# An order table with one phase per engine in a four-layer graph network, an own transfer for the residual's tokens, and a whole-state copy moved to ScalarE

**Profiler page.** One profiled execution on the slowest core, in us unless ns is written; L12 is line 12 of the kernel. 1 busy time (PEld: TensorE's weight loads), 2 busy tenths in 40 slices (PEclk: granted clock), 3 DMA queues, 4 the chain that ended last, 5 costly groups with the idle time before them and its releaser, 6 DMA issues.

```text
span 1552.8 us, 30305 instructions
## 1 busy us (share of the span) xinstructions
PE 1446.0 (93%) x11725; PEld 1235.8 (80%) x11725; DVE 1070.1 (69%) x2423; ACT 914.1 (59%) x1664; POOL 445.9 (29%) x421
## 2 busy tenths in 40 slices
PE   7889999999999999999999999999999999999764
PEld 6678787888888888888888888888888888888653
DVE  4455767777686777768677776867777686777562
ACT  4545566665666656576665657666565666655432
POOL 4122222413232241323224032322404233240411
PEclk9999999999999999999999999999999999999785
DMA  4000000000000000000000000000000000000000
GB/s 148 1 15 1 15 1 1 28 1 28 1 27 0 0 27 0 27 0 27 0 0 27 0 27 0 27 0 0 27 0 27 0 27 0 0 14 1 14 15 14
DMA packets 20891, 22.03 MB, mean 14 GB/s; under 512 B 1552, under 2 KB 19728, under 8 KB 20848
## 3 DMA queue, kind: packets, MB, share of 16 engines
q1 hardware_dynamic: 20224, 21.04, 4.2%
q0 software_dynamic: 624, 0.40, 0.1%
HBM read 13.05 MB, written 8.39 MB: 14 GB/s over the span
## 4 chain that ended last, share of the span: by engine, by line
PE 88%; DVE 6%; ACT 3%; issue 3%; POOL 1%; DMA 0%; SPq 0%; DVEq 0%; ACTq 0%; POOLq 0%
PE psA L501 42%; PE psB L501 8%; PE psA L541 6%; PE psC L516 6%; PE psB L516 5%; PE psA L592 3%; PE psC L602 2%; PE psB L602 2%; PE psB L658 2%; PE psB L722 2%; PE psC L767 2%; PE psB L712 2%; PE psC L501 2%; PE psB L701 1%; DVE h_tok L1093 1%
## 5 line engine op out<-in xcount | busy, mean ns | idle before, releaser
L370 POOL TENSOR_TENSOR hl<-tr,hh 128x512 fp32r<-128x512 f32 x96 | 122.6, 1297 | 497.9 <-ACT hh L853 497.9
L841 ACT COPY tz<-psA 128x512 f32<-128x512 f32 x96 | 56.3, 587 | 121.9 <-PE psA L501 120.6
L1063 DVE SCALAR_TENSOR_TENSOR tr<-tr,h 128x512 f32<-128x512 f32 x96 | 66.2, 691 | 83.7 <-ACT tr L849 82.7
L1058 DVE TENSOR_TENSOR al<-psA,ah 128x512 fp32r<-128x512 f32 x96 | 62.2, 685 | 73.5 <-ACT ah L836 73.2
L864 ACT ACTIVATE th<-psA,bias_h 128x512 f32<-128x512 f32 x96 | 64.4, 687 | 80.8 <-PE psA L501 80.8
L849 ACT ACTIVATE tr<-psA,bias_r 128x512 f32<-128x512 f32 x96 | 65.5, 685 | 50.4 <-PE psA L501 49.3
L1126 DVE TENSOR_TENSOR yTl<-psB,yTh 128x512 fp32r<-128x512 f32 x64 | 41.2, 686 | 74.2 <-ACT yTh L901 74.2
L882 ACT ACTIVATE y<-pre,ln_nbC,ln_rsC 128x256 f32<-128x256 f32 x128 | 66.4, 590 | 43.1 <-POOL ln_nbC L381 43.1
L1069 DVE TENSOR_TENSOR tz<-psA,tz 128x512 f32<-128x512 f32 x96 | 66.4, 691 | 36.4 <-PE psA L501 36.2
L1078 DVE SCALAR_TENSOR_TENSOR th<-tz,th 128x512 f32<-128x512 f32 x96 | 80.0, 833 | 10.0
L1075 DVE TENSOR_TENSOR th<-th,h 128x512 f32<-128x512 f32 x96 | 68.2, 710 | 27.0 <-ACT th L864 27.0
(11 more groups left out here) (242 smaller groups left out, 4612.3 us busy)
## 6 DMA issues: line engine op xcount, KB each, us to landing
x_in<-in_x_dram SPq DMA_DIRECT2D x16, 512.0 KB, 4.1
out_dram<-y SPq DMA_DIRECT2D x16, 512.0 KB, 3.0
probs<-in_L_gnn_w_w_dram SPq DMA_DIRECT2D x2, 512.0 KB, 6.0
y<-in_L_gnn_w_qkv_dram SPq DMA_DIRECT2D x2, 384.0 KB, 10.1
probsT<-in_L_gnn_u_w_dram SPq DMA_DIRECT2D x2, 256.0 KB, 6.5
probsT<-in_L_gnn_w_w_dram SPq DMA_DIRECT2D x1, 512.0 KB, 8.1
pre<-in_L_gnn_Wv_dram SPq DMA_DIRECT2D x1, 256.0 KB, 8.6
pre<-in_L_gnn_Wq_dram SPq DMA_DIRECT2D x1, 256.0 KB, 8.0
```

The source lines that it names most:

```text
L370: nc.gpsimd.tensor_tensor(rhl[:, f, :], rh[:, f, :], rhh[:, f, :].bitcast(F32), ALU.subtract).then_inc(rhl_ready.s, 1)
L1063: nc.vector.scalar_tensor_tensor(out=rh[:, f, :], in0=tr[:, f, :], scalar=1.0, in1=h[:, f, :], op0=ALU.add, op1=ALU.mult).then_inc(rh_read ...
```

**Timings so far.**

| | before |
|---|---|
| median of 3 runs | 1555.44 us |
| profiled execution: its time / its span | 1554.62 us / 1552.8 us |
| TensorE (PE) busy | 1446.0 us, 93% of the span |
| VectorE (DVE) busy | 1070.1 us, 69% |
| ScalarE (ACT) busy | 914.1 us, 59% |
| GpSimd (POOL) busy | 445.9 us, 29% |
| chain that ended last | PE 88%, DVE 6%, ACT 3% |
| mean granted TensorE clock | 0.974 of full speed |

**Task.**

```python
# A: gated network, three steps
for _ in range(3):
    a = adj @ h                                   # in and out matrices are the same
    z = sigmoid([a, a] @ w3.T + h @ u3.T + ...); r = sigmoid([a, a] @ w4.T + h @ u3.T + ...)
    h = (1 - z) * h + z * tanh([a, a] @ w5.T + (r * h) @ u5.T + ...)
x = layernorm(x + h)
# B, first part: relation without a softmax
rel = adj.T * (q @ k.T); x = layernorm(x + (rel / norm(rel)) @ v)
# B, second part and C, first part: masked attention with 8 heads, projection, inner layer norm
o = heads(softmax(mask(q @ k.T * scale))) @ w_proj + b_proj
x = layernorm(x + o + ln(o) * gamma + beta)
# C, second part: additive attention
hh = x @ W; e = leaky_relu(hh @ a1 + (hh @ a2).T) * adj
x = layernorm(x + elu(softmax(e) @ hh + beta * hh))
```

**Change tried.** Each entry of the table now carries four phases, for TensorE, ScalarE, VectorE and GpSimd. An engine sorts the table by its own phase modulo 1000; a phase of 1000 or more means the group of one iteration earlier. The residual's tokens `x_res`, until now copied from `x_in` by GpSimd, are fetched by a DMA of their own. The whole transposed state `yT` of the relation layer, until now the sum of its high and low part on GpSimd, is copied from PSUM by ScalarE, and TensorE waits for that copy before it writes those banks again.

```diff
 ORDER = [
-    ("B", "scores", 3, 1), ("A", "gate_u", 2, 1), ("C", "turn_att", 0, 1), ("B", "softmax", 0, 1),
...
+    ("A", "turn_h", 2, (1200, 0, 1205, 0)), ("A", "normalise_x", 0, (0, 1437, 0, 0)),
...
-            for stream, name, n, late in ORDER:
-                g = i + {"P": 3, "A": 3, "B": 2, "C": 1}[stream] - late
+            for stream, name, n, phase in sorted(ORDER, key=lambda entry: entry[3][x] % 1000):
+                g = i + {"P": 3, "A": 3, "B": 2, "C": 1}[stream] - phase[x] // 1000
...
+            def load_residual(g):
+                if not first(g):
+                    sp.wait_ge(pre1_ready.s, pre1_ready.at(g - 1, 2))
+                sp.dma_start(x_res[:, :, :], x_g[bass.ds(g, 1)].rearrange("a p t d -> (a p) t d")
+                             ).then_inc(xres_loaded.s, 16)
...
-                nc.gpsimd.tensor_copy(x_res[:, :, :], x_in[:, :, :]).then_inc(x_copied.s, 1)
...
-                    nc.gpsimd.tensor_tensor(yT[:, f, :], yTh[:, f, :].bitcast(F32), yTl[:, f, :].bitcast(F32), ALU.add
-                                            ).then_inc(yT_whole.s, 1)
...
             def products_v(g, n):
+                pe.wait_ge(yT_whole.s, yT_whole.at(g, H))
...
             def products_t(g, n):
+                if not first(g):
+                    act.wait_ge(rel_ready.s, rel_ready.at(g - 1, 2))
+                for f in range(H):
+                    act.wait_ge(yTl_ready.s, yTl_ready.at(g, f + 1))
+                    nc.scalar.copy(yT[:, f, :], pair0[:, f, :]).then_inc(yT_whole.s, 1)
```

More of the change, by code:

```diff
@@ L194, in gnn_kernel @@
         x_loaded = sig("x_loaded", 16)
-        x_copied = sig("x_copied", 1)
+        xres_loaded = sig("xres_loaded", 16)
         xT_ready = sig("xT_ready", H)
@@ L254, in gnn_kernel, with run @@
         e_sum = psC[:, 1, 0:T * N].rearrange("p (t j) -> p t j", j=N)
-        def run(chunks, i):
-            for stream, name, n, late in ORDER:
-                g = i + {"P": 3, "A": 3, "B": 2, "C": 1}[stream] - late
+        def run(x, chunks, i):
+            for stream, name, n, phase in sorted(ORDER, key=lambda entry: entry[3][x] % 1000):
+                g = i + {"P": 3, "A": 3, "B": 2, "C": 1}[stream] - phase[x] // 1000
                 if stream == "P" and not first(g):
@@ L263, in run, with whole_program @@
                     chunks[name](g, n)
-        def whole_program(eng, chunks):
+        def whole_program(eng, x, chunks):
             for i in range(-3, 1):
-                run(chunks, i)
+                run(x, chunks, i)
             with eng.Fori(1, GROUPS - 3) as g:
-                run(chunks, g)
+                run(x, chunks, g)
             for i in range(GROUPS - 3, GROUPS):
-                run(chunks, i)
+                run(x, chunks, i)
         def first(g):
@@ L282, in turn_x @@
                 if not first(g):
-                    sp.wait_ge(x_copied.s, x_copied.at(g - 1, 1))
                     sp.wait_ge(aT_ready.s, aT_ready.at(g - 1, H))
@@ L295, in run_ahead @@
                     turn_x(gA, 0)
+                    load_residual(gA)
                 if gB is not None:
@@ L310, in _ @@
             sp.dma_start(adj2[N:P, :], adj).then_inc(p_load["adj2"].s, 16)
+            load_residual(0)
             for g in range(1, 3):
@@ L424, in elu @@
                                             y3[:, 2 * k:2 * k + 2, :], ALU.add).then_inc(pre4_ready.s, 1)
[L426 to L430, removed]
+            whole_program(pool, 3, dict(gate_r=gate_r, stats_x=stats_x, stats_y=stats_y, stats=stats, mix1=mix1, product_q=product_q,
                                      project=project, elu=elu))
@@ L769, in mix3 @@
                         last.then_inc(mix3_ready.s, 1)
-            whole_program(pe, dict(
+            whole_program(pe, 0, dict(
                 prep_gates=prep_gates, prep_b=prep_b, prep_b_low=prep_b_low, prep_done=prep_done,
@@ L979, in elu @@
                                          ).then_inc(elu_exp.s, 1)
-            whole_program(act, dict(
+            whole_program(act, 1, dict(
                 prep_gates=prep_gates, prep_b=prep_b, prep_c=prep_c, prep_done=prep_done,
@@ L1089, in turn_h @@
                 src = tok(psA)
-                dve.wait_ge(x_copied.s, x_copied.at(g, 1))
+                dve.wait_ge(xres_loaded.s, xres_loaded.at(g, 16))
                 for k in range(2):
@@ L1231, in elu @@
                     TT(pre[:, rows, :], tok(psC)[:, rows, :], y4[:, rows, :], ALU.max).then_inc(elu_ready.s, 1)
-            whole_program(dve, dict(
+            whole_program(dve, 2, dict(
                 prep_gates=prep_gates, prep_b_low=prep_b_low, prep_c=prep_c, prep_done=prep_done,
```

**Outcome.** Faster: a run takes 1.7% less time than it did.

The kernel after takes 1527.25 us (median of 4 runs, 1525.12 to 1529.09), the kernel before 1553.95 us in the same comparison: a ratio of 0.9827 with a 95% interval of 0.9814 to 0.984, 26.7 us faster. The profiled execution took 1529.09 us, its span is 1527.2 us, 25.6 us shorter than before.

A forecast was written before the change was run, and what follows sets the result against it. The prediction took TensorE to bound the kernel, 96 to 97% busy in the middle. From 1555 us it took 22 us of removed waits and added 3 us at the end: 1536 us, forecast as 1537 us, range 1522 to 1554.

The forecast's parts named there:

- The first cause: Middle groups: waits of next tokens' transposes (1.2 us) and neighbour products (0.24 us) both go, 1.46 us x 15 groups = 22 us.
- the step that failed: Middle groups: POOL loses 4 us each but is 27% busy and off the path, so its moves bring no gain.
- the wait of 1.0 us put down to "issue": Middle groups: relation products keep their place behind the transposed state, so their 1.0 us per group stays.
- The own DMA for the residual's tokens: Each group: the residual's DMA has nearly a whole group to land; no gain from it.
- The loss at the end: Last groups: the last layer's token products of the group before enter the last attention's chain; 3 us set against the gain.
- The strongest way to slower: Token products wait for ScalarE's whole-state copies; if other entries hold ScalarE, 2 us per group, about 1566 us; slower 0.10.

**Why the prediction came out in its range with one of its steps wrong.**

The prediction was 1537 us (1522 to 1554), faster with a chance of 0.80; the kernel takes 1527.25 us. The direction and the range held. One step failed, one term was too small, and the gain of 26.7 us has two causes: the new table of phases brings 18.5 us of it when it stands alone, and taking the whole-state sum off GpSimd brings 8.9 us when the moves stand alone. No step of the prediction stood for the second one; the range held it only because it reached 15 us below the forecast, and that part is luck. For the table itself the forecast was 22 - 3 = 19 us.

The first cause was forecast. The next tokens' transposes waited 1.2 us in each of 15 groups for VectorE's sum of the state and the residual, and the prediction said that the attention's products, which the table puts between, would cover this and that the 0.24 us wait of the neighbour products would go as well: 22 us. The two waits fell from 18.5 to 1.1 us and from 3.3 to 0.2 us, 20.5 us. With the attention's products alone put back behind the transposes the kernel took 1540.96 us, 13.7 us more, and the transposes waited 18.3 us again in the 15 groups. The new table without the two moves off GpSimd took 1534.45 us against 1552.91 us.

The second cause is the step that failed. The prediction said that the moves off GpSimd bring no gain, since GpSimd is 27% busy (29% by the page before) and off the path, and that the wait of 1.0 us put down to "issue" belongs to the relation's products and stays. That wait stood in front of the mixing products (the masked relation times `v1`), two chunks later, and was TensorE waiting for VectorE's mask, the product of the relation and `adj`. VectorE was late because GpSimd summed the whole state while VectorE updated the other stream's state: one VectorE operation took 1.60 us beside that sum and 0.69 us without it. With the sum moved to ScalarE alone, in the old order, the kernel took 1543.56 us against 1552.89 us, 9 us less, and the wait was gone. With a sum that nothing reads added again on GpSimd it took 1560.03 us, 16 us more than without, and the VectorE operation took 1.59 us again. In the kernel after, the wait fell from 13.5 to 3.4 us over the span.

The held operation reads two buffers in SBUF (`tz` and `th`), and so does GpSimd's sum. The Trainium skill, "SBUF — State Buffer", section "Who interferes with whom", states that a VectorE instruction with two SBUF inputs contends with a GpSimd instruction that reads SBUF, and that the port pair they share is an exclusive lock. The trace of the kernel before agrees: the operation, which takes 0.69 us alone, began at 910.99 us and ended at 912.59 us, 0.56 us after GpSimd's sum ended at 912.03 us.

The own DMA for the residual's tokens was said to bring nothing, and it brings nothing that can be seen: with and without it the kernel took 1543.97 us and 1543.56 us in the old order, with the sum on ScalarE in both.

The loss at the end was mis-sized. The prediction set 3 us for the last groups, as the last layer's products of the group before come into the last attention's chain. From the last mixing product to the end the kernel needs 102.5 us and needed 97.1 us, 5.4 us more, with TensorE busy for nearly the same time (52.6 and 52.3 us). TensorE's waits for the attention's exponentials, which come in the last groups, rose from 2.1 to 5.5 us. That fits the mixture of the two chains, but no run isolated it.

The strongest way to slower was that the token products (the relation layer's state times its weights) wait for ScalarE's whole-state copies. In the kernel after, TensorE does not wait there in the middle of the run. With the sum that nothing reads added on GpSimd in the old order it does, 0.84 us a group, because ScalarE's copies of the state then come late. The mechanism was right and its condition was not met.

The two causes nearly add: 18.5 us for the table alone and 8.9 us for the moves alone are 27.4 us, and both together brought 26.7 us. What the new place of the projection and its statistics is worth stays open. With these put back late in the new table the kernel took 1582.05 us, and TensorE waited 3.0 us a group in front of the mixing products. VectorE's update waits for ScalarE there, 1.75 and 1.41 us in one group, which points to ScalarE's new phases not fitting VectorE's old order, though no run changed ScalarE's phases alone. It does not tell what that one place brings.

**What to carry to other kernels.**

A wait put down to "issue" is to be followed one step back: find what the instruction reads, and see on the timeline when the producing engine delivered it and which of its operations took longer than their like. An engine with low busy share can still be on the path when its operations run beside those of VectorE, so look for one operation whose duration doubles only beside GpSimd, and then whether anything waits for it. When each engine has an order of its own, an entry moved for one or two engines can be late for a third, and a table is to be tested as a whole.

**What the runs showed of the hardware that was not expected.**

With the new table and without the moves, a GpSimd addition over 128 x 512 held even a VectorE operation on 128 x 4: it took 0.76 us beside the addition, and its mean in the kernel after is 171 ns. GpSimd is held as well: in the kernel before, the two instructions of the whole-state sum in one group took 1.30 us and, where the second met a VectorE operation already running, 1.75 us.

Such a meeting does not always cost time. The kernel after has a new one, between another GpSimd addition and the operation that applies the reset gate (`tr`):

```profile
968.24 3.12 POOL L431 TENSOR_TENSOR pre<-pre,y 128x512 f32<-128x512 f32 x2 [1.48 <-DVE pre L1241]
...
969.13 2.77 DVE L1073 SCALAR_TENSOR_TENSOR tr<-tr,h 128x512 f32<-128x512 f32 x2
```

The two VectorE operations take 2.77 us together, where one alone takes 0.69 us, and yet TensorE has no wait behind them from 400 to 1400 us.

With the projection's products, its sum and its statistics put back late in the new table, TensorE's granted clock fell after the wait of 2.9 us in front of the mixing products. The windows behind it (length, busy times, granted clock):

```profile
935.00:938.30 3.30, 3.30 (x24) 2.15 (x25) 1.29 (x2) 1.18 (x4) 0.00 (x0) 0.57 0.00 0
938.30:945.00 6.70, 6.70 (x42) 5.57 (x41) 4.51 (x17) 2.42 (x4) 1.86 (x2) 1.00 0.00 0
```

A mean of 0.57 means that most of that stretch ran at the lower level of 1.2 GHz. The mixing products took 631 ns at the median there and 376 ns in the kernel after, 3.33 us for all 16 and not 1.95 us. In 15 groups that would be 15 x 1.38 = 21 us; TensorE's busy time over the whole span grew by 13.1 us (1455.6 and 1442.5 us). With 40.7 - 3.4 = 37 us more of waiting this is about the 51.0 us by which the two traced spans differ (1578.2 and 1527.2 us; the medians differ by 54.8 us). After the wait of 1.0 us in the kernel before, the clock stayed at 1.00.
